# Mamba preparation in column halves: a shorter logarithm, one weight tile for step and B/C rows, and the splits on another engine

## What was changed

The polynomial has degree 4 and no real root, so e is multiplied by two quadratics; the cap moves ahead of exp, as a cap at log 0.11 in the pass that takes the step's product from PSUM; the rates are negated in place of the logarithm. One stationary tile holds the step's input weights in columns 0 to 63 and the B/C weights twice in columns 64 to 127, so one product gives both; the third copy of the B/C rows and the rounding to bf16 are GpSimd copies. Exp, squares, products and splits go by two column halves of 896, both channel halves in one instruction. The gates' products run chunk by chunk between the step's products, and ScalarE loads the Silu table at the start of the block. Four DMA loads and two memsets of the earlier stage are gone. Lines of "..." mark what is left out.

```diff
@@ -215,18 +214,17 @@
                      (m.alog[:, :, :], d["L1_attn_a_log"].rearrange("(h p) s -> p h s", p=P)),
                      (m.scale[:, :], d["L1_attn_norm_scale"].rearrange("(p a) -> p a", a=1)),
                      (m.win[:, :], d["L1_attn_in_proj_w"]),
-                     (m.wdt_in[:, :, :], d["L1_attn_dt_in_w"].rearrange("(h p) r -> p h r", p=P)),
+                     (m.mixed[:, :, 0:MAMBA_R], d["L1_attn_dt_in_w"].rearrange("(h p) r -> p h r", p=P)),
                      (m.wdt_out[:, :], d["L1_attn_dt_out_w"]),
-                     (m.dtb[:, :], d["L1_attn_dt_in_b"].rearrange("(p a) -> p a", a=1)),
+                     (m.mixedb[0:MAMBA_R, :], d["L1_attn_dt_in_b"].rearrange("(p a) -> p a", a=1)),
...
-    sp.wait_ge(zeroed, 2)
-    for p in (0, 2, 3):
+    for p in (2, 3):
         for k, w in enumerate(("b", "c")):
             at = slice(32 * p + DS * k, 32 * p + DS * (k + 1))
-            sp.dma_start(m.wbc[:, :, at], d[f"L1_attn_{w}_proj_w"].rearrange("(h p) s -> p h s", p=P)).then_inc(m.loaded, 16)
-            sp.dma_start(m.bcb[at, :], d[f"L1_attn_{w}_proj_b"].rearrange("(p a) -> p a", a=1)).then_inc(m.loaded, 16)
+            sp.dma_start(m.mixed[:, :, at], d[f"L1_attn_{w}_proj_w"].rearrange("(h p) s -> p h s", p=P)).then_inc(m.loaded, 16)
+            sp.dma_start(m.mixedb[at, :], d[f"L1_attn_{w}_proj_b"].rearrange("(p a) -> p a", a=1)).then_inc(m.loaded, 16)
...
@@ -2073,19 +2068,21 @@
         BIAS_U, BIAS_Z, CONV_B, DT_B, DT_B2, SKIP, TAP = 0, 1, 2, 3, 4, 5, 6
         with scope(core, "mi") as (sb2, _):
             xnT = m.xnT
-            win, wdt_in, wdt_out, dtb, wbc, bcb = m.win, m.wdt_in, m.wdt_out, m.dtb, m.wbc, m.bcb
+            win, mixed, wdt_out, mixedb = m.win, m.mixed, m.wdt_out, m.mixedb
             TP = L + 3
             pre = sb2("pre", [P, H2, B, TP])
             dtr = sb2("dtr", [R, T])
             ubias = sb2("ubias", [P, H2])
             bc = sb2("bc", [P, T])
             e1 = sb2("e1", [P, H2, T])
-            names = "neg zero bias pu ur pz zr conv u pr r pd e low_e squares pbc bc split high low".split()
+            names = "neg zero bias pu ur pz zr conv u pr r pd e squares bc high split low rates".split()
             s = {n: core.sem(f"mi_{n}") for n in names}
             chain = core.shared("mi_chain")
-            real_root, factors = log1p_factors(DT_TOP)
+            factors = log1p_factors(DT_TOP)
+            PAIR = 2 * CH
+            LOG_TOP = float(np.log(DT_TOP))
             roots = sb2("roots", [P, 2])
             squares = (pre[:, :, :, :].rearrange("p h b t -> p (h b t)")[:, 0:H2 * T].rearrange("p (h t) -> p h t", h=H2),
                        sb2("square", [P, H2, T]))
@@ -2099,14 +2096,49 @@
                     return slice(c * CH, (c + 1) * CH)
+                def pair(q):
+                    return slice(q * PAIR, (q + 1) * PAIR)
                 @block.gpsimd
                 def _(pool):
+                    pool.memset(bc3[RB:2 * RB, :], 0.0).then_inc(s["bias"], 1)
+                    pool.wait_ge(s["bias"], 1)
                     pool.wait_ge(core.mamba.loaded, MAMBA_LOADED)
                     pool.tensor_scalar(bout[:, :], bout[:, :], 0.5, None, ALU.mult).then_inc(s["bias"], 1)
-                    pool.wait_ge(s["bias"], 1)
+                    pool.wait_ge(s["bias"], 2)
                     pool.tensor_tensor(core.x_tm[:, :, :], core.x_tm[:, :, :], over(bout[:, :].unsqueeze(1), [T2, NT, D]),
-                                       ALU.add)
+                                       ALU.add).then_inc(s["bias"], 1)
+                    pool.wait_ge(s["bias"], 3)
+                    def highest(c):
+                        pool.wait_ge(s["bc"], c + 1)
+                        if c:
+                            pool.wait_ge(s["high"], 2 * c)
+                        pool.tensor_copy(bc3[0:RB, cols(c)], bc[2 * RB:3 * RB, cols(c)]).then_inc(s["high"], 1)
+                        pool.wait_ge(s["high"], 2 * c + 1)
+                        pool.tensor_copy(bc3[2 * RB:P, cols(c)], bc[2 * RB:P, cols(c)]).then_inc(s["high"], 1)
+                    def lower(q, part):
+                        pool.wait_ge(s["split"], 2 * q + part + 1)
+                        rows = slice((2 + part) * RB, P)
+                        pool.tensor_copy(bc3[rows, pair(q)], bc[rows, pair(q)]).then_inc(s["low"], 1)
+                    for c in range(NC):
+                        highest(c)
+                        if c == 2:
+                            pool.wait_ge(s["high"], 2 * (c + 1))
+                            lower(0, 0)
+                            pool.wait_ge(s["low"], 1)
+                            lower(0, 1)
+                            pool.wait_ge(s["low"], 2)
+                    pool.wait_ge(s["high"], 2 * NC)
+                    lower(1, 0)
+                    pool.wait_ge(s["low"], 3)
+                    lower(1, 1)
                 @block.tensor
                 def _(pe):
@@ -2119,9 +2151,9 @@
                     def outer(c, h):
                         k = c * H2 + h
-                        if k >= 4:
-                            pe.wait_ge(s["zr"], k - 3)
-                        pe.matmul(ps[:, 4 + k % 4, 0:CH], win[:, (H2 + h) * P:(H2 + h + 1) * P], xnT[:, cols(c)], start=True,
+                        if k >= 2:
+                            pe.wait_ge(s["zr"], k - 1)
+                        pe.matmul(ps[:, 4 + k % 2, 0:CH], win[:, (H2 + h) * P:(H2 + h + 1) * P], xnT[:, cols(c)], start=True,
                                   stop=True).then_inc(s["pz"], 1)
                     def steps_in(c):
@@ -2130,21 +2162,13 @@
                             pe.wait_ge(s["ur"], H2 * NC)
                         if c >= 2:
                             pe.wait_ge(s["r"], c - 1)
-                        for h in range(H2):
-                            last = pe.matmul(ps[0:R, c % 2, 0:CH], wdt_in[:, h, :], u[:, h, cols(c)], start=(h == 0), stop=(h == 1))
-                        last.then_inc(s["pr"], 1)
-                    def rows_bc(c):
-                        if c >= 2:
                             pe.wait_ge(s["bc"], c - 1)
                         for h in range(H2):
-                            last = pe.matmul(ps[:, 2 + c % 2, 0:CH], wbc[:, h, :], u[:, h, cols(c)], start=(h == 0), stop=(h == 1))
-                        last.then_inc(s["pbc"], 1)
+                            last = pe.matmul(ps[:, c % 2, 0:CH], mixed[:, h, :], u[:, h, cols(c)], start=(h == 0), stop=(h == 1))
+                        last.then_inc(s["pr"], 1)
                     def steps_out(c):
                         pe.wait_ge(s["r"], c + 1)
-                        if c == 0:
-                            pe.wait_ge(s["zr"], H2 * NC)
                         for h in range(H2):
                             k = c * H2 + h
                             if k >= 2:
@@ -2156,20 +2180,18 @@
                     for c in range(NC):
                         for h in range(H2):
                             inner(c, h)
-                    for c in range(NC):
-                        for h in range(H2):
-                            outer(c, h)
+                    for h in range(H2):
+                        outer(0, h)
                     for c in range(NC):
                         steps_in(c)
-                        if c:
-                            steps_out(c - 1)
-                        if c < NC - 1:
-                            rows_bc(c)
-                    steps_out(NC - 1)
-                    rows_bc(NC - 1)
+                        if c + 1 < NC:
+                            for h in range(H2):
+                                outer(c + 1, h)
+                        steps_out(c)
                 @block.scalar
                 def _(act):
+                    load_tables(nc, act, SILU_TABLES)
                     act.wait_ge(s["zero"], 3)
                     for k in range(H2 * NC):
                         c, h = k // H2, k % H2
@@ -2180,7 +2202,7 @@
                         for h in range(H2):
                             k = c * H2 + h
                             act.wait_ge(s["pz"], k + 1)
-                            act.activation(sz[:, h, cols(c)], ps[:, 4 + k % 4, 0:CH], ACT.Silu,
+                            act.activation(sz[:, h, cols(c)], ps[:, 4 + k % 2, 0:CH], ACT.Silu,
                                            bias=col[:, h, BIAS_Z:BIAS_Z + 1]).then_inc(s["zr"], 1)
                     def inputs(c):
@@ -2191,47 +2213,26 @@
                     def low_rank(c):
                         act.wait_ge(s["pr"], c + 1)
-                        act.activation(dtr[:, cols(c)], ps[0:R, c % 2, 0:CH], ACT.Identity, bias=dtb[:, :]).then_inc(s["r"], 1)
-                    def take_bc(c):
-                        act.wait_ge(s["pbc"], c + 1)
-                        act.activation(bc3[:, cols(c)], ps[:, 2 + c % 2, 0:CH], ACT.Tanh, bias=bcb[:, :]).then_inc(s["high"], 1)
```

(153 more changed lines are left out.)

## What the kernel has to compute

```python
def _L1_attn_ref(x, norm_scale, in_proj_w, in_proj_b, out_proj_w, out_proj_b, dt_in_w, dt_in_b, dt_out_w,
                 dt_out_b, b_proj_w, b_proj_b, c_proj_w, c_proj_b, conv_kernel, conv_bias, a_log, d, dt_bias):
    residual = x
    xn = x * jax.lax.rsqrt(jnp.mean(jnp.square(x), axis=-1, keepdims=True) + RMS_EPS) * norm_scale
    u, z = jnp.split(xn @ in_proj_w + in_proj_b, 2, axis=-1)
    u = jax.nn.silu(_causal_depthwise_conv1d(u, conv_kernel, conv_bias))      # four taps
    dt = (u @ dt_in_w + dt_in_b) @ dt_out_w + dt_out_b + dt_bias              # rank 64
    dt = jnp.clip(jax.nn.softplus(dt), 0.001, 0.1)
    b = jnp.tanh(u @ b_proj_w + b_proj_b)
    c = jnp.tanh(u @ c_proj_w + c_proj_b)
    y = _selective_scan(u, dt, b, c, -jnp.exp(a_log), d)                      # the scan stage that follows
    y = (y * jax.nn.silu(z)) @ out_proj_w + out_proj_b
    return residual + y
```

## The kernel as it stood

| | before |
|---|---|
| median of three runs | 1165.86 us |
| the profiled execution | 1164.89 us, span 1163.1 us |
| busy over the span | PE 976.2, DVE 970.8, ACT 686.2, POOL 609.7 us |
| first product of the preparation starts | 752.69 us |
| last VectorE pass of the preparation | 807.32 us, 2.09 us long (two instructions) |
| first product of the scan stage starts | 809.71 us |

### Its profile

The page is one execution under the profiler, slowest core; times in us unless marked ns, Lnnn a source line. Parts: engine busy times, 40 slices in busy tenths (PEclk is TensorE's granted clock), DMA queues, the critical chain, the costliest instruction groups (busy, mean ns, idle before and its releaser), DMA issues. The chain is left out here.

```text
span 1163.1 us, 21432 instructions
## 1 busy us (share of the span) xinstructions
PE 976.2 (84%) x7919; PEld 726.4 (62%) x7919; DVE 970.8 (83%) x1835; ACT 686.2 (59%) x1465; POOL 609.7 (52%) x831
## 2 busy tenths in 40 slices
PE   8889998487699999999999888591678787878796
PEld 5556655164699999999999756440233333646655
DVE  6989999958699999999997466777999999677575
ACT  5577765044466666666666455376656566267563
POOL 5600000012898888888885332101999999325370
PEclk8599988798799999999999999895798998889989
DMA  4000000021311211221200010000100000000001
GB/s 79 1 2 1 1 1 1 1 61 62 142 43 67 80 71 65 80 73 65 78 28 1 1 25 1 1 1 29 42 1 0 1 0 1 1 1 3 2 0 33
DMA packets 22717, 33.31 MB, mean 29 GB/s; under 512 B 9189, under 2 KB 17845, under 8 KB 22613
## 3 DMA queue, kind: packets, MB, share of 16 engines
q1 hardware_dynamic: 22101, 31.89, 8.4%
q10 hardware_dynamic: 512, 0.05, 0.0%
HBM read 31.02 MB, written 0.92 MB: 27 GB/s over the span
## 5 line engine op out<-in xcount | busy, mean ns | idle before, releaser
L2415 POOL TENSOR_TENSOR m_h_in<-m_dtu,xT 128x896 f32<-128x896 f32 x64 | 132.0, 2089 | 56.1 <-ACT xT L2436 56.1
L825 DVE SCALAR_TENSOR_TENSOR l0r_u<-l0r_u,l0r_a_col 128x1024 f32<-128x1024 f32 x110 | 136.2, 1279 | 5.0 <-ACT l0r_u L732 4.9
L2492 DVE TENSOR_TENSOR_SCAN m_hs<-msp_da,m_h_in 128x896 f32<-128x896 f32 x64 | 129.0, 2017 | 5.9 <-ACT msp_da L2454 5.3
L1255 POOL TENSOR_TENSOR bl_sc<-bl_sc,bl_topall 125x1456 f32<-125x1456 f32 x32 | 105.3, 3290 | 50.3 <-ACT bl_topall L1418 50.3
L732 ACT ACTIVATE l0r_u<-l0r_pu 128x512 f32<-128x512 f32 x218 | 109.4, 637 | 29.5 <-PE l0r_pu L632 29.1
L632 PE MATMUL l0r_pu<-l0r_xs,l0r_eb 32*128 32x256 f32 x896 | 108.2, 462 | 6.0 <-ACT l0r_u L732 3.9
L938 POOL MEMSET bq_lT<- 128x256 f32 x1 | 0.3, 312 | 191.6 <-POOLq L550 191.6
L1492 PEld LDWEIGHTS bl_pS<-b_qw,bl_xcT 128*125 128x125 f32 x768 | 99.1, 189 | 0.2
L632 PEld LDWEIGHTS l0r_pu<-l0r_xs,l0r_eb 32*128 32x128 f32 x896 | 74.5, 210 | 38.5 <-ACT l0r_u L732 27.8
L1492 PE MATMUL bl_pS<-b_qw,bl_xcT 128*125 128x112 f32 x768 | 98.4, 271 | 0.0
L2374 PE MATMUL msp_py<-m_hc,ident 128*128 128x448 f32 x192 | 92.5, 612 | 3.2 <-DVE mg_gT L2483 3.2
(11 more groups left out here) (412 smaller groups left out, 2374.8 us busy)
## 6 DMA issues: line engine op xcount, KB each, us to landing
b_xc<-in_ctx SPq DMA_DIRECT2D x16, 750.0 KB
bl_more<-in_ctx SPq DMA_DIRECT2D x16, 750.0 KB
x_tm<-in_x SPq DMA_DIRECT2D x1, 896.0 KB, 8.6
cw_cT<-in_ctx_headT SPq DMA_DIRECT2D x1, 896.0 KB, 4.5
out_dram<-x_tm SPq DMA_DIRECT2D x4, 224.0 KB, 2.5
l0r_xr<-in_x SPq DMA_DIRECT2D x4, 192.0 KB, 4.7
w_up<-in_L_ffn_w SPq DMA_DIRECT2D x1, 512.0 KB, 4.0
w_down<-in_L_ffn_w SPq DMA_DIRECT2D x1, 512.0 KB, 5.2
```

The source lines that it names most:

```text
L825: ve.scalar_tensor_tensor(state(c, i, r), prev, a_col[:, :], state(c, i, r), ALU.mult, ALU.add).then_inc(s["step"], 1)
L1255: pool.tensor_tensor(sc[0:KP, n % 3, :, :], sc[0:KP, n % 3, :, :], over(topall[0:KP, n % 2, :].unsqueeze(1), [KP, KT + 1, QR]), ALU.subtra ...
L2415: pool.tensor_tensor(h_in[:, n % NI, :, :], dtu[:, k % 2, :, :], both_halves(bs[:, n % NB, :]), ALU.mult).then_inc(s["db"], 1)
L2492: ve.tensor_tensor_scan(hs[:, n % NS, :, :].rearrange("p h q -> p (h q)"), da[:, n % 2, 0:H2 * CH], h_in[:, n % NI, :, :].rearrange("p h q ...
```

## Expected

The prediction took the preparation's chain (convolution, step product, VectorE's lower-bound pass, then VectorE's tail) as the bound: 1165.9 - 2.9 (last step pass earlier) - 7.8 (shorter tail), near 1155.2 us, range 1151.0 to 1159.8.

## On the chip

New time over old: 0.9948, so faster.

The changed kernel took 1163.41 us (median of 20 runs, 1157.49 to 1167.53), the kernel before 1168.31 us (median of 20 runs, 1164.53 to 1173.85). The ratio is 0.9948, 95% interval 0.9935 to 0.9961, or about 6 us less (4.6 to 7.6). The ratio is taken over the single runs and is not the quotient of the two medians, which lie 4.9 us apart. The forecast was 1155.2 us, 10.7 us less than the three runs known then; the kernel is faster, by about half of that.

What follows compares the result with a forecast made beforehand.

Steps and rivals of the forecast that it cites:

- VectorE's passes after the last step pass are the chain: Preparation's tail, VectorE almost alone until the scan stage: removing the root's product and caps leaves 15.3 of 23.1 us, winning 7.8.
- the prediction's 2.1 us for that wait: Tail on VectorE: about 2.1 us of waiting for the first half's exp and squares, 1.78 us each on ScalarE.
- the last step pass would end 2.9 us earlier: Preparation's first part: table load of 1.28 us into idle start, fewer evictions ahead; end near 783.4 instead of 786.3 us.
- GpSimd's copies hide under VectorE's products: Tail: copies cost at most 0.95 us per 448 columns, about 2 us per half, hidden under VectorE's products.
- The terms that the forecast lists for the tail: VectorE's tail after the change: four products 7.9, three half-width subtractions 3.0, clamp 2.1, waiting about 2.1 us; some 15.3 us.
- The other way out that the prediction named: First table set lacks tanh: eight reloads of 1.28 us on the chain, near 1166 us; chance within 0.5% 0.10.

## Review

### Why the prediction was right in direction and wrong in size

**The main cause of the measured outcome.** The preparation of the Mamba block became 6.9 us shorter (57.0 to 50.1 us from its first product to the scan stage's first), and the time fell by about 6 us (ratio 0.9948, 0.9935 to 0.9961). 5.8 us of the 6.9 came in the tail on VectorE, where the product with the polynomial's real root, 3.95 us, and the two caps of 1.09 us went and the rest was cut into column halves; 1.2 us came in the part ahead of it. Another 3.0 us of gain was lost to GpSimd instructions that the change itself put beside VectorE's short passes: with those moved away the stretch was 47.1 us and the time 0.9904 (0.9866 to 0.9942) of the kernel before. That loss is read from the stretch; in the times alone it is not clear of noise.

**That VectorE's passes after the last step pass are the chain: right, but only with the halves.** The prediction counted every VectorE pass taken out as time. With the logarithm alone put into the kernel before, the same passes taken out (3.95 us and two of 1.09 us) gave only 2.4 us in the trace and 0.9979 (0.9951 to 1.0007) in time, because VectorE then waited 6.6 us in all for ScalarE's tanh, squares and rounding, against 3.0 us for exp before. The rest of the tail's gain goes to the exp and squares by column halves, both channel halves in one instruction, with splits between products; that is a difference of two kernels, since the halves were not run alone. In the changed kernel VectorE waits once there, 1.85 us, and the prediction's 2.1 us for that wait was near.

**That the last step pass would end 2.9 us earlier: the first step that failed.** It ended 1.2 us earlier (32.4 us after the first product, 33.6 before). The forecast walked the new order through with the head's old durations, and overlooked what the new clearing of 32 rows does at the start of GpSimd's work. It takes 1.58 us and pushes the residual's bias add, 4.51 us, into VectorE's first pair of tap passes, which then took 3.35 us instead of 1.70 us; everything behind them on VectorE moved by 1.65 us. With the clearing moved to the end of GpSimd's work the pair took 1.72 us and the last step pass ended after 30.8 us, 2.8 us earlier than before. So the table load and the new order together were worth what the prediction said; how much of it each brings was not separated. In VectorE's rows this gain is shorter waits for the step products: 1.87 + 3.61 + 0.42 = 5.9 us before, 0.58 + 1.63 = 2.2 us after, less a subtraction of 1.09 us that now lies between them.

**That GpSimd's copies hide under VectorE's products: the second step that failed.** The forecast put them at nothing. VectorE did indeed wait for none of them, and yet they cost it time: the negation of the rates took 0.92 us and the last clamp 1.71 us, each begun under a rounding copy and done only behind its end. With the two copies on ScalarE they took 0.17 and 1.09 us, and the stretch fell by 1.4 us. The prediction asked how long a copy takes and whether a consumer waits for it, and not what it does to an engine that shares no data with it.

**The account.** Forecast stretch: 57.0 - 10.7 = 46.3 us. Measured: 50.1 us. Clearing in the head 1.65 us, copies in the tail 1.4 us; with both moved 47.1 us, leaving 0.8 us of the sum unassigned to a run. Of that the rows show small terms: three half-width subtractions of 1.09 instead of 1.0 us, a first product of 2.32 us, over a GpSimd copy, instead of 2.0 us, and the negation of 0.17 us, which the sum leaves out. (The terms that the forecast lists for the tail add up to 15.1 us; it wrote 15.3.)

**Another part of the miss is the baseline.** The forecast started from 1165.86 us, a median of three runs; 20 runs gave 1168.31 us. The same saving from there would have been 1157.6 us. Of the 5.8 us from there to the measured 1163.4 us the stretch accounts for 3.8; the other 2.0 lie in the scatter of the runs or outside the preparation, and no run assigns them. The other way out that the prediction named, that the loaded table lacks tanh, did not happen: in the stretch one table load stands at the start, in idle time, and one before exp.

**The mechanism, by the traces.** A GpSimd instruction and a VectorE pass that reads one SBUF tile into SBUF (taps, clamp, negation) did not run side by side in any row shown here: the one that came second ended only behind the first, by little less than the time that it takes alone (the last clamp by 0.95 us, 1.09 alone; the negation by 0.04 us, 0.17 alone: 0.13 to 0.14 us less in both), and the trace counts all of it as busy. Passes with two SBUF inputs held GpSimd copies off in turn: 5.02 us for a copy that takes 0.55 us alone, through one run of taps until VectorE's next pass on PSUM. A clearing on GpSimd, which reads nothing, ran under a two-input product without loss: 1.58 us as when VectorE was idle, and the product 2.32 us as without a clearing. The Trainium skill says this in "SBUF — State Buffer", section "SBUF: two separate sides": "The shared pair is an exclusive lock, not a bandwidth split", held for the whole instruction by whichever starts first, a GpSimd instruction or one of VectorE in a two-port mode, or with two SBUF inputs against a GpSimd instruction that reads SBUF. The traces agree, in both directions and in the exception for the clearing, with the numbers above. That a shared port is what stands behind it, and which VectorE passes are in a two-port mode, no row here shows; the rows show only who lasts until whose end.

### What to carry to other kernels

Before work is moved to an idle GpSimd, lay its instructions in time beside VectorE's one-input SBUF passes: here a copy that VectorE never waited for cost 0.6 to 0.75 us for each short pass that met it, and a 1.58 us clearing ahead of a 4.51 us add cost 1.65 us at the head. A short pass that is much longer than its twin elsewhere (1.71 against 1.09 us) can be such a meeting; look for the other engine's row that ends with it or shortly ahead of it. And taking passes off a chain pays only as far as the next engine's results are there: the shorter logarithm alone brought 2.4 us, and the larger part of the tail's 5.8 us came only together with the halves that feed VectorE earlier.

### What the runs showed of the hardware that was not expected

GpSimd got no turn between VectorE instructions: a 32x448 copy lasted 5.02 us, through eight tap passes in a row, and ended half a microsecond after VectorE had turned to PSUM, where a copy of 64x448 took 0.56 us. The next 32x448 copy met the next run of taps and lasted 4.74 us. And time lost in this way is not to be seen as idle time: in the changed kernel VectorE was busy for 41.5 us of the stretch, with the clearing and the two late copies moved away for 38.5 us, by the same 55 instructions, and its idle time was 8.56 us in both, so that no wait holds any of the 3.0 us.
